# First attention's scores: from split bf16 rows to fp32 on four 32-row tiles, with the causal mask on GpSimd

## The chip, the cores and the metric

The kernel runs on the 8 cores of one Trainium2 chip. Every core works on its own sequence of 512 tokens and they exchange nothing. The metric is the device time in microseconds of the slowest core: 197.11 us, the median of three runs (196.72 to 197.11).

## The reference, cut to what matters

The input is 8 sequences of 512 tokens with 128 features. A layer norm is followed by a causal attention of 16 heads of 8 features with rotated queries and keys and a bias that falls with distance, then come two layers of a windowed attention with an MLP. The change is in the first attention alone.

```python
q_rot, k_rot = _rotate(q, cos, sin), _rotate(k, cos, sin)       # 16 heads of 8
scores = einsum('bhqd,bhkd->bhqk', q_rot, k_rot) / sqrt(8)
scores = scores - |i - j| / xi * e_g                            # decay bias
scores = where(tril, scores, -inf)
attn = softmax(scores); out = einsum('bhqk,bhkd->bhqd', attn, v); out @ Wo.T
```

Where the mask lets a score through, i >= j, so the bias is a sum of a term of the query and a term of the key; both are carried as extra rows of the score product.

## The kernel before, in words

One core holds its 512 tokens in four blocks of 128. The program has three stages.

**The start.** SP's queue (SyncE) issues every load. ScalarE and VectorE make the cosines and sines of the angles, TensorE projects to q, k and v, and VectorE rotates (`rot`). Each rotated value is split in three bf16 parts (`part`, by ScalarE copies and VectorE subtractions), and `pack` (L415) lays the parts out by DMA as 96 rows of `q_both` (in the memory named pT) and `kP`, plus 12 rows for the decay. `q_of_par` (L422) multiplies by 0 or 1 so that a pair of heads can share the rows of `kP`.

**The core of the attention.** Scores are computed twice. `a_scores` (L1002) computes queries by keys, 40 slots (`S_SLOTS`) in a ring of three PSUM banks; `a_maxima` (L814) takes the negated maxima of rows on VectorE, `a_max_parts` splits them in three bf16 parts, `a_max_turn` (L1035) transposes them, ScalarE copies them to `mT`, and SP's queue lays them in as three more rows of qP. Then `a_scores_t` (L1045) computes keys by queries with the maximum already subtracted, 48 units in three other banks; ScalarE takes the exponentials into `pT` (L626), and `a_values` (L1066) multiplies by the values, with one column tile of TensorE for each head of a group of four. Each block on the diagonal gets a mask of -1e30 by a second matmul (L1020, L1061). A head has four matmuls of scores, of 512, 384, 256 and 128 columns, and as many of scores_t. The order of all this on TensorE is `CORE`, a sort by hand-set times. Engines run their own lists in order and meet by semaphores.

**The rest.** A projection by `awo`, and four jobs (two layers by two halves) of the windowed attention and MLP, in the order of the table `STEP`. It takes the span from 79.7 us on.

Of the kernel before, what the change touches and what calls it, by code (L numbers as in the profile page):

```python
# [12 lines left out]
F32 = mybir.dt.float32  # L13
BF16 = mybir.dt.bfloat16
# [24 lines left out]
Q_PARTS, K_PARTS = (2, 1, 0, 0, 0, 1), (0, 0, 0, 1, 2, 1)  # L39
SEG_ROWS = 2 * AD  # L40
DECAY_ROW = len(Q_PARTS) * SEG_ROWS
MAX_ROW = DECAY_ROW + 12
ROWS = MAX_ROW + 3
DEC_ROWS = 2 * 2 * 3 * PAIRS
BF16_ONES = 1.0019378662109375
# [11 lines left out]
S_SLOTS = [slot for h in range(0, AH, 2)  # L57
           for slot in (((h, 3, 0),), ((h + 1, 3, 0),), ((h, 2, 0), (h, 0, 384)), ((h + 1, 2, 0), (h + 1, 0, 384)),
                        ((h, 1, 0), (h + 1, 1, 256)))]
S_PAIR = len(S_SLOTS) // PAIRS  # L60
S_GROUP = len(S_SLOTS) // GROUPS

MAX_PIECES = [(0, 1), (1, 1)] + [(2 * g, 2) for g in range(1, GROUPS)]
S_REDUCES = [1 if slot[0][1] == 1 else len(slot) for slot in S_SLOTS]
S_MAXIMA = [sum(S_REDUCES[:n + 1]) for n in range(len(S_SLOTS))]
# [3 lines left out]

S_PACE, S_LATER = 4.74, (0, 0, 0.5, 1.6)  # L70
ST_PACE, ST_START = 4.13, (74.9, 144.1, 190.8, 246.1)
VALUES_AT = {0: 34.0, 1: 51.9, 3: 62.0, 2: 68.7}
TURN_MAX, TURN_OUT = (46.0, 59.7, 110.2, 159.5, 206.8), (214.8, 263.8, 275.6, 354.0)

MAX_COPY, OUT_COPY = (0, 0, 9, 16, 28), (17, 30, 41, 48)
MAX_PARTS, NORMALIZE = ((4, 4, 4, 5), (9, 9, 9, 10), (19, 19, 19, 20), (29, 29, 29, 30), (39, 39, 39, 39)), (40, 40, 40, 40)

def core_order():  # L80

    work = [(S_PACE * n + S_LATER[n // S_GROUP], ("scores", n, 0)) for n in range(len(S_SLOTS))]
    for g in range(GROUPS):
        work += [(ST_START[g] + ST_PACE * n, ("scores_t", ST_UNITS * g + n, 0)) for n in range(ST_UNITS)]
        work += [(ST_START[g] + VALUES_AT[j], ("values", g, j)) for j in (0, 1, 3, 2)]
        work += [(TURN_OUT[g], ("out", g, 0))]
    work += [(TURN_MAX[i], ("max", i, 0)) for i in range(len(MAX_PIECES))]
    return [what for _, what in sorted(work, key=lambda w: w[0])]

CORE = core_order()

MISC = [what[:2] for what in CORE if what[0] in ("max", "out")]

# [57 lines left out]
def build(nc, d, out):  # L152
    with ExitStack() as ctx:
# [8 lines left out]
        masks = sb("masks", [P, 4, P])  # L162
        causal = sb("causal", [P, 2, P], BF16)
# [10 lines left out]
        angle_in = sb("angle_in", [P, TOK + 5])  # L174
# [3 lines left out]
        dec_in = sb("dec_in", [DEC_ROWS, TOK + 5])  # L178
        dec = sb("dec", [DEC_ROWS, 6])
        dec_c = sb("dec_c", [DEC_ROWS, 2, TOK])  # L180
        dec_part = sb("dec_part", [DEC_ROWS, 3, TOK], BF16)
# [10 lines left out]
        part = sb("part", [P, 2, 3, TOK], BF16)  # L192
        qP = sb("qP", [P, 2, PAIRS, TOK], BF16)
        kP = sb("kP", [P, PAIRS, TOK], BF16)
        negm = sb("negm", [P, NT, 2, PAIRS])
        negm_r = sb("negm_r", [P, NT, 2, PAIRS])
        negm_p = sb("negm_p", [P, PAIRS * NT * 2 * 3], BF16)
        mT = sb("mT", [12, 2, TOK], BF16)
# [4 lines left out]
        before_pT = pT_flat[:, 0:13 * TOK].rearrange("p (n t) -> p n t", t=TOK)  # L203
        q_both = pT_flat[:, 13 * TOK:17 * TOK].bitcast(BF16).rearrange("p (a t) -> p a t", t=TOK)
        theta, prod, rot, rest = before_pT[:, 0:5], before_pT[:, 5:9], before_pT[:, 9:11], before_pT[:, 11:13]
# [19 lines left out]
        gT = part[:, 0, 0:2, :].rearrange("p n t -> p (n t)").bitcast(F32)  # L225

        after_kP = kP[:].bitcast(F32)
# [27 lines left out]
        front_in = sem("front_in")  # L255
        mats_in = sem("mats_in")
        masks_in = sem("masks_in")
# [9 lines left out]
        q_decay_in = sem("q_decay_in")  # L267
        k_decay_in = sem("k_decay_in")
# [10 lines left out]
        a_hi = sem("a_hi")  # L279
        a_rest = sem("a_rest")  # L280
        a_mid = sem("a_mid")
        a_lo = sem("a_lo")
        a_q_packed = sem("a_q_packed")
        a_q_packed_low = sem("a_q_packed_low")
        a_k_packed = sem("a_k_packed")
        a_k_packed_mid = sem("a_k_packed_mid")
        a_q_par = sem("a_q_par", 2)
        a_q_par_later = sem("a_q_par_later", 2 * (GROUPS - 1))
        a_filled = sem("a_filled")
        a_v = sem("a_v")  # L290
        a_s = sem("a_s")
        a_max = sem("a_max")
        a_maxparts = sem("a_maxparts")
# [4 lines left out]
        a_exp = sem("a_exp")  # L298
        a_pv = sem("a_pv")
# [47 lines left out]
        y_out = sem("y_out")  # L347

        N_FRONT, N_MATS, N_MASKS, N_LAYER = 16, 16, 48, 16 * (5 + 6 * LAYERS)
        N_FILLS = 9  # L350
        N_TABLES = 6 * LAYERS
        N_Q_PACKED = 16 * (3 + 2)
        N_K_PACKED = 16 * (3 + 1)
        N_K_PACKED_MID = 16 * 2
# [86 lines left out]
        def _(sp):  # L441
# [20 lines left out]
            for l in range(LAYERS):  # L462
# [3 lines left out]
                if l < LAYERS - 1:  # L466
                    load_mlp(l)
# [888 lines left out]
```

## Time and profile before

| what | us |
|---|---|
| runs, median (range) | 197.11 (196.72 to 197.11) |
| the profiled execution's own time | 197.32 |
| its span, slowest core (core 1) | 195.5 |
| spans of all cores | 193.2 to 195.5 |
| first matmul of `a_scores` | starts 32.80 |
| last transpose of the attention's output (L1084) | ends about 79.7 |
| busy: PE 173.0, PEld 119.4, DVE 130.4, ACT 121.6, POOL 44.5 | |

PE is TensorE's matmuls and PEld its weight loads, DVE is VectorE, ACT ScalarE, POOL GpSimd, SPq the queue of SyncE that issues DMAs. An fp32 matmul leaves two records of each kind in the trace, a bf16 one leaves one.

### The profile page before, as it was taken

Reading aid. Unit: us, or ns where it says so; the run is one execution under the profiler, and the core shown is the slowest. Engines: PE = TensorE matmul, PEld = TensorE weight load, DVE = VectorE, ACT = ScalarE, POOL = GpSimd, SP = SyncE. Lnnn points to the kernel's source line nnn. Section 1 sums busy time; section 2 is a strip of 40 time slices with the busy share of each in tenths; the row PEclk is TensorE's granted clock in tenths of the full one; section 3 lists DMA queues with packets and bytes.
Section 4 is the critical chain, followed back from the end, with each engine's and each line's share of the span. In section 5 each row is a group of like instructions: output and inputs, shape, how many; then the busy total and the mean of one; then the engine's idle time right before and its main releaser. Section 6 shows DMA issues by size and latency. Waiting matters only on the chain.

```text
span 195.5 us, 4035 instructions; the slowest of 8 cores (193.2 to 195.5 us)
## 1 busy us (share of the span) xinstructions
PE 173.0 (88%) x1568; PEld 119.4 (61%) x1568; DVE 130.4 (67%) x295; ACT 121.6 (62%) x233; POOL 44.5 (23%) x52
## 2 busy tenths in 40 slices
PE   7679902779999999899989999999998999999994
PEld 7448901436465545685856577655776557767882
DVE  6599503999997202208989977789686896877032
ACT  2283405729367877265577657987697676796363
POOL 4000780001900000003910580006800059000000
PEclk9999995899999999999999999999999999999999
DMA  5999980003000000000300003000040000300000
GB/s 108 282 289 278 190 158 22 2 1 112 3 5 3 3 3 0 0 3 0 82 27 3 2 3 82 3 0 3 0 110 3 3 0 0 83 4 30 0 0 27
DMA packets 6928, 9.42 MB, mean 48 GB/s; under 512 B 1156, under 2 KB 4926, under 8 KB 6910
## 3 DMA queue, kind: packets, MB, share of 16 engines
q1 hardware_dynamic: 6766, 8.78, 17.8%
q0 software_dynamic: 144, 0.39, 1.1%
q8 instruction: 12, 0.20, 0.5%
q14 instruction: 6, 0.05, 0.1%
HBM read 5.32 MB, written 0.26 MB: 29 GB/s over the span
## 4 chain that ended last, share of the span: by engine, by line
PE 56%; DVE 17%; ACT 12%; DMA 7%; SPq 3%; issue 3%; DVEq 0%; ACTq 0%
PE ps L967 7%; PE ps L1204 7%; PE ps L1076 5%; PE ps L1059 5%; DMA pT<-dec_part 4%; PE ps L1138 4%; PE ps L1160 4%; DVE negm L824 4%; PE ps L1018 4%; PE ps L984 3%; SPq L420 3%; DMA angle_in<-in_angle 3%; PE ps L1184 3%; PE ps L1190 2%; PE ps L1061 2%
## 5 line engine op out<-in xcount | busy, mean ns | idle before, releaser
L536 POOL TENSOR_TENSOR pT<-pT 128x512 f32<-128x512 f32 x16 | 20.3, 1271 | 83.0 <-DVE pT L932 78.3
L984 PEld LDWEIGHTS ps<-mean_w 128*128 128x128 f32 x208 | 26.6, 201 | 3.4 <-issue 2.2
L984 PE MATMUL ps<-mean_w 128*128 128x128 f32 x208 | 27.3, 286 | 1.0 <-POOL eps L508 1.0
L626 ACT ACTIVATE pT<-ps 128x512 f32<-128x512 f32 (+1 forms) x48 | 22.6, 524 | 7.8 <-PE ps L1061 7.2
L1018 PE MATMUL ps<-kP,qP 108*128 108x384 bf16 (+2 forms) x64 | 17.5, 323 | 9.3 <-DVE qP L425 7.9
L967 PE MATMUL ps<-mats,pT 128*128 128x128 f32 x160 | 25.1, 281 | 0.2 <-DVE pT L884 0.2
L967 PEld LDWEIGHTS ps<-mats,pT 128*128 128x128 f32 x160 | 17.6, 140 | 8.9 <-DVE pT L884 2.5
L824 DVE TENSOR_REDUCE negm<-ps 128x1 f32<-128x512 f32 (+2 forms) x48 | 21.5, 504 | 2.3 <-PE ps L1020 2.3
L1204 PE MATMUL ps<-wqkv,hT 128*128 128x512 f32 x32 | 17.1, 620 | 1.5 <-ACT hT L651 1.0
L1018 PEld LDWEIGHTS ps<-kP,qP 108*128 108x128 bf16 x64 | 6.6, 104 | 16.8 <-issue 9.4
L1059 PE MATMUL ps<-qP,kP 111*128 111x384 bf16 (+2 forms) x64 | 16.0, 301 | 0.0
L682 ACT ACTIVATE pT<-ps 128x512 f32<-128x512 f32 x16 | 9.6, 598 | 7.0 <-PE ps L1204 6.8
L920 DVE TENSOR_REDUCE ss<-pT 128x8 f32<-128x512 f32 x16 | 10.8, 678 | 3.8 <-ACT pT L682 3.8
L1138 PEld LDWEIGHTS ps<-v_cross,pT 128*64 128x64 f32 x128 | 8.6, 137 | 7.3 <-ACT pT L714 4.9
L1020 PE MATMUL ps<-causal,ident_b 128*128 128x128 bf16 x64 | 12.8, 231 | 0.0
L714 ACT COPY pT<-ps 128x512 f32<-128x512 f32 x16 | 9.3, 582 | 5.2 <-PE ps L967 5.2
L1061 PE MATMUL ps<-causal,ident_b 128*128 128x128 bf16 x64 | 12.2, 220 | 0.0
L932 DVE TENSOR_TENSOR pT<-ps,f_rot 128x256 f32<-128x256 f32 x32 | 11.9, 415 | 0.0
L952 DVE TENSOR_TENSOR pT<-ps,nm 128x512 f32<-128x512 f32 x16 | 11.1, 691 | 1.2 <-PE ps L967 0.7
L425 ACT ACTIVATE qP<-pT,angle_in 108x1024 bf16<-108x1024 bf16 x6 | 6.3, 1135 | 8.7 <-DMA pT<-dec_part 8.7
L1076 PE MATMUL ps<-pT,vA 128*32 128x512 f32 (+3 forms) x128 | 11.5, 443 | 0.0
L1184 PE MATMUL ps<-oP,w 128*128 128x256 f32 (+1 forms) x48 | 11.1, 381 | 0.0
(145 smaller groups left out, 344.3 us busy)
## 6 DMA issues: line engine op xcount, KB each, us to landing
v_cross<-v_own SPq DMA_DIRECT2D x6, 260.0 KB, 3.5
wqkv<-in_wqkv SPq DMA_DIRECT2D x2, 512.0 KB
w<-in_w SPq DMA_DIRECT2D x2, 341.0 KB
pT<-part SPq DMA_DIRECT2D x5, 128.0 KB, 5.9
rope<-in_rope SPq DMA_DIRECT2D x1, 512.0 KB
wqkv<-in_wqkv SPq DMA_DIRECT2D x2, 256.0 KB
wo<-in_wo SPq DMA_DIRECT2D x2, 256.0 KB
kP<-part SPq DMA_DIRECT2D x4, 128.0 KB, 7.2
```

What stands on the lines that cost most here:

```text
L536: pool.tensor_tensor(r[:, u, :], t1[:, u % 2, :], t2[:, u % 2, :], ALU.add).then_inc(f_rope, 1)
L626: act.activation(pT[:, g % 2, head, col:col + w], ps[:, ST_BANK0 + m % ST_BANKS, 0:w], ACT.Exp).then_inc(a_exp, 1)
L824: dve.tensor_reduce(negm[:, t, h % 2, h // 2:h // 2 + 1], bank[:, off:off + P * (t + 1)], AX.X, ALU.max, negate=True).then_inc(a_max, 1)
L967: last = pe.transpose(bank[:, P * t:P * t + P], src(t), ident)
L984: pe.matmul(ps[:, bank, 0:P], mean_w[:], mean_w[:], start=True, stop=True)
L1018: pe.matmul(bank[:, off:off + P * (t + 1)], qP[0:MAX_ROW, h % 2, h // 2, P * t:P * t + P], kP[0:MAX_ROW, h // 2, 0:P * (t + 1)], start=Tru ...
L1059: pe.matmul(bank[:, off:off + w], kP[0:ROWS, h // 2, P * j:P * j + P], qP[0:ROWS, h % 2, h // 2, P * j:TOK], start=(c == 0), stop=False, s ...
L1061: last = pe.matmul(bank[:, off:off + P], ident_b[:], causal[:, 1, :], start=False, stop=True, skip_group_check=True)
L1076: last = pe.matmul(ps[32 * hh:32 * hh + 32, PV_BANK, P * j:TOK], vA[:, j, GROUP * g + hh, :], pT[:, g % 2, hh, col:col + w], start=(j == 0 ...
L1138: pe.matmul(ps[0:64, output_bank(j, w), cols], pTf[:, w % 2, c, 0:64], v_cross[:, HT * half + i, h, :], start=True, stop=True, skip_group_ ...
L1184: pe.matmul(bank[0:w], w1[:, layer, c0:c0 + w], nT[:, half_cols(j)], start=True, stop=True, skip_group_check=True).then_inc(f_w1, 1)
L1204: pe.matmul(ps[:, BANKS_QK[u % 2], :], hT[:, P * t:P * t + P], wqkv[:, layer, CH * P * kind:CH * P * (kind + 1)], start=True, stop=True).t ...
```

## The change

The scores of the first attention are no longer taken from bf16 parts. `qP` and `kP` are fp32, and a head has 8 rows, one or two of decay and one for the maximum: `ROWS_S` = 10 or `ROWS_ST` = 11 rows, placed at partition 0, 32, 64 or 96, so that a head's matmuls run on one 32-row tile of TensorE (`tile_of`: heads 0, 1, 2, 3 of each group on tiles 0, 2, 1, 3). `part`, `q_both`, `a_remainder`, `a_lowest`, `a_max_parts` and `q_of_par` go. The mask of `a_scores` becomes four matmuls of 32 columns on the head's own tile; the mask of `a_scores_t` goes, and GpSimd sets the masked values of `pT` to zero after the exponential (`a_keep_causal`), for which `a_values` now waits. `a_scores` has 48 slots, six per pair of heads. Positions are made on GpSimd by an iota; loads are issued in another order, with the second layer's behind the first maxima. The warming matmuls ahead of the scores go from 35 to 14. The order of the core comes from a table of numbers, `ATT`, of which a line is shown.

```diff
+def tile_of(h):
+    return 2 * (h % 2) + h // 2 % 2
+ATT = {
+    "scores": (9, 39, 69, 206, 267, 333, 408, 442, 505, 605, 666, 732, 808, 841, 935, 1005, 1065, 1137, 1207, 1267,
...
-        qP = sb("qP", [P, 2, PAIRS, TOK], BF16)
-        kP = sb("kP", [P, PAIRS, TOK], BF16)
+        qP = sb("qP", [P, GROUPS, TOK])
+        kP = sb("kP", [P, GROUPS, TOK])
...
+        def spread(queue, side):
+            queue.wait_ge(a_rot, side + 1)
+            for h in range(GROUP):
+                par, odd = h % 2, h // 2
+                queue.dma_start((qP, kP)[side][tile_rows(h, AD), :, :],
+                                rot[WIN * par + odd:WIN * par + WIN:2, side, :]).then_inc(a_spread, 16)
+        def tile_rows(h, n):
+            return slice(TILE * tile_of(h), TILE * tile_of(h) + n)
...
+            pool.iota(pos[:], pattern=[[1, TOK]], base=0, channel_multiplier=0,
+                      allow_small_or_imprecise_dtypes=True).then_inc(pos_made, 1)
             pool.memset(eps[:, 0:1], LN_EPS).then_inc(fills, 1)
...
+            def a_keep_causal(m):
...
+                pool.wait_ge(a_exp, m + 1)
+                pool.affine_select(own, own, pattern=[[0, count], [1, P]], compare_op=ALU.is_ge, fill=0.0, base=0,
+                                   channel_multiplier=-1).then_inc(a_causal, 1)
...
+            dve.wait_ge(pos_made, 1)
+            dve.tensor_scalar(angle, pos[:], angle_in[:, 4:5], gate[:, 2:3], ALU.mult, ALU.mult).then_inc(steps, 1)
...
+            def causal_mask(bank, off, h, s):
+                rows = tile_rows(h, SUB)
+                for a in range(P // SUB):
+                    last = pe.matmul(bank[:, off + SUB * a:off + SUB * a + SUB], causal[rows, a, s, :], ident_b[rows, rows],
+                                     start=False, stop=True, skip_group_check=True)
+                return last
...
                 for h, t, off in S_SLOTS[n]:
-                    pe.matmul(bank[:, off:off + P * (t + 1)], qP[0:MAX_ROW, h % 2, h // 2, P * t:P * t + P],
-                              kP[0:MAX_ROW, h // 2, 0:P * (t + 1)], start=True, stop=False, skip_group_check=True)
-                    last = pe.matmul(bank[:, off + P * t:off + P * t + P], ident_b[:], causal[:, 0, :],
-                                     start=False, stop=True, skip_group_check=True)
+                    rows = tile_rows(h, ROWS_S)
+                    pe.matmul(bank[:, off:off + P * (t + 1)], qP[rows, g, P * t:P * t + P], kP[rows, g, 0:P * (t + 1)],
+                              start=True, stop=False, skip_group_check=True)
+                    last = causal_mask(bank, off + P * t, h, 1)
...
-            keep_warm(35)
+            keep_warm(14)
...
-                    pe.matmul(bank[:, off:off + w], kP[0:ROWS, h // 2, P * j:P * j + P],
-                              qP[0:ROWS, h % 2, h // 2, P * j:TOK], start=(c == 0), stop=False, skip_group_check=True)
-                    last = pe.matmul(bank[:, off:off + P], ident_b[:], causal[:, 1, :], start=False, stop=True,
-                                     skip_group_check=True)
+                    rows = tile_rows(h, ROWS_ST)
+                    last = pe.matmul(bank[:, off:off + w], kP[rows, g, P * j:P * j + P], qP[rows, g, P * j:TOK],
+                                     start=True, stop=True, skip_group_check=True)
...
-                pe.wait_ge(a_exp, ST_UNITS * g + last_unit + 1)
+                pe.wait_ge(a_causal, ST_UNITS * g + last_unit + 1)
```

On TensorE, where the first transposed scores enter (pair 2 of the heads in `a_scores`, heads 0 and 1 in `a_scores_t`), the program before has these rows; `kP,qP` is a matmul of `a_scores`, `qP,kP` one of `a_scores_t`, `causal` a mask.

```order
63 L1018 MATMUL ps<-kP,qP 128x512 [waits a_max]
64 L1020 MATMUL ps<-causal,ident_b 128x128
65 L1059 MATMUL ps<-qP,kP 128x512 [waits a_max_in0]
66 L1061 MATMUL ps<-causal,ident_b 128x128
67 L1018 MATMUL ps<-kP,qP 128x512 [waits a_max]
68 L1020 MATMUL ps<-causal,ident_b 128x128
69 L1059 MATMUL ps<-qP,kP 128x512
70 L1061 MATMUL ps<-causal,ident_b 128x128
```

At the same place the changed program has these:

```order
44 L972 MATMUL ps<-kP,qP 128x512
45 L954 MATMUL ps<-ident_b,causal 128x32 x4
46 L993 MATMUL ps<-mats,negm 8x128
47 L1013 MATMUL ps<-qP,kP 128x512
48 L972 MATMUL ps<-kP,qP 128x384
49 L954 MATMUL ps<-ident_b,causal 128x32 x4
50 L972 MATMUL ps<-kP,qP 128x128
51 L954 MATMUL ps<-ident_b,causal 128x32 x4
52 L1013 MATMUL ps<-qP,kP 128x512
```

Row 47 is head 0 on tile 0, row 44 is head 5 on tile 2, rows 48 and 50 are head 4 on tile 0, and row 52 is head 1 on tile 2: the heads that alternate here, in both kinds of product, are those of tiles 0 and 2. The one mask of 128 columns is now four of 32.

On SP's queue, from the last loads of the first layer to the first maxima, the program before has:

```order
15 L465 DMA wo<-in_wo 128x4x128
16 L454 DMA w<-in_w 128x682
17 L455 DMA w<-in_w 128x2x128
18 L457 DMA w<-in_w 85x128
19 L463 DMA wqkv<-in_wqkv 128x1024
20 L464 DMA wqkv<-in_wqkv 128x512
21 L465 DMA wo<-in_wo 128x4x128
22 L420 DMA pT<-part 16x8x512 x5
23 L420 DMA kP<-part 16x8x512 x3
24 L475 DMA pT<-dec_part 6x8x512
25 L476 DMA kP<-dec_part 6x8x512
26 L420 DMA kP<-part 16x8x512
```

and the changed one, whose rows ahead of these hold 26 loads in place of 22 (four small ones of `dec_in`, four of the masks):

```order
18 L455 DMA wo<-in_wo 128x4x128
19 L465 DMA qP<-dec_c 4x4x512
20 L466 DMA kP<-dec_c 4x4x512
21 L416 DMA qP<-pT 8x4x512 x4
22 L416 DMA kP<-pT 8x4x512 x4
23 L447 DMA w<-in_w 128x682
```

Six loads have moved behind the rows of q and k, of which SP's queue issues eight DMAs and two of decay where SP and GpSimd issued twelve and two.

At the head of GpSimd's queue the changed program has these rows (before, the row marked ISA stood ahead of the first table product of L522, behind all memsets):

```order
6 L501 MEMSET mean_w 128x128
7 L502 ISA
8 L502 IOTA pos 128x512
9 L504 MEMSET eps 128x1
10 L505 MEMSET eps 128x1
11 L506 MEMSET vA 128x2048
```

VectorE's first angle product now stands behind the iota, and ScalarE's logarithm of the variance behind the memset of eps, which follows it.

## Rows read from the trace of the kernel before

**Rows 1.** The page: span, and the clock granted to TensorE in 40 slices.

```profile
span 195.5 us, 4035 instructions; the slowest of 8 cores (193.2 to 195.5 us)
...
PEclk9999995899999999999999999999999999999999
```

**Rows 2.** Stages: PE, PEld, DVE, ACT, POOL busy, granted clock, DMA share, GB/s.

```profile
16.60:32.80 16.20, 8.28 (x76) 8.11 (x74) 6.29 (x11) 4.92 (x8) 7.78 (x7) 0.88 0.79 168
32.80:43.90 11.10, 8.93 (x61) 4.75 (x62) 10.16 (x29) 6.21 (x7) 0.00 (x0) 0.86 0.00 1
43.90:79.70 35.80, 35.09 (x363) 19.70 (x363) 20.18 (x55) 25.70 (x55) 6.09 (x12) 1.00 0.06 17
```

**Rows 3.** The chain that ended last, at the start: start us, us, what.

```profile
7.70 0.50 DVE pT L745
...
16.65 0.65 SPq L420
...
22.75 8.61 DMA pT<-dec_part
...
31.55 0.90 DVE qP L425 x2
...
32.80 0.58 PE ps L1018
```

**Rows 4.** SP's queue by time: the first and the twentieth issue.

```profile
0.75 0.38 SPq L442 DMA_DIRECT2D xT<-in_x  x1
...
11.63 0.47 SPq L463 DMA_DIRECT2D wqkv<-in_wqkv  x1
```

**Rows 5.** DMA issues: KB each, median us from issue to landing.

```profile
v_cross<-v_own SPq DMA_DIRECT2D x6, 260.0 KB, 3.5
...
kP<-part SPq DMA_DIRECT2D x4, 128.0 KB, 7.2
...
out<-sq SPq DMA_DIRECT2D x2, 128.0 KB, 1.7
```

**Rows 6.** The same chain in the core: bf16 scores and masks, then the values.

```profile
46.31 0.22 PE ps L1059
46.53 0.06 PE ps L1061
...
47.14 0.17 PE ps L1059
47.36 0.06 PE ps L1059
...
48.44 0.11 PE ps L1059
...
48.61 0.99 PE ps L1076 x8
...
51.87 0.78 PE ps L1076 x8
...
53.44 0.35 PE ps L1076 x8
...
54.23 0.57 PE ps L1076 x8
```

**Rows 7.** The same chain in the jobs: 16 tiled fp32 matmuls, one of 512 columns.

```profile
98.79 0.87 PE ps L1248 x32
...
131.52 0.86 PE ps L1214 x2
```

**Rows 8.** Instructions by time: the warming matmuls ahead of the scores; a maximum.

```profile
16.89 7.98 PE L984 MATMUL ps<-mean_w 128*128 128x128 f32 x70
...
37.28 0.68 DVE L824 TENSOR_REDUCE negm<-ps 128x1 f32<-128x512 f32 x1
37.88 0.16 DVE L841 TENSOR_TENSOR negm_p<-negm_r,negm_p 128x8 bf16<-128x8 f32 x1
```

**Rows 9.** Groups of GpSimd: busy us, mean ns, idle before, releaser.

```profile
L525 POOL TENSOR_TENSOR f_rot<-rope,qkscale 128x128 f32<-128x128 f32 x8 | 3.5, 449 | 0.0
...
L522 POOL TENSOR_TENSOR f_rot<-rope,qkscale 128x256 f32<-128x256 f32 x4 | 2.9, 717 | 19.7 <-DMA w<-in_w 19.7
```

More of the change, by code:

```diff
@@ L55 @@
 UNIT_ORDER = [(0, 0), (0, 1), (1, 0), (1, 1), (0, 2), (0, 3), (1, 2), (1, 3), (2, 0), (2, 1), (2, 2), (2, 3)]
-S_SLOTS = [slot for h in range(0, AH, 2)
-           for slot in (((h, 3, 0),), ((h + 1, 3, 0),), ((h, 2, 0), (h, 0, 384)), ((h + 1, 2, 0), (h + 1, 0, 384)),
-                        ((h, 1, 0), (h + 1, 1, 256)))]
+S_SLOTS = [tuple((2 * pair + par, t, off) for t, off in tiles)
+           for pair in range(PAIRS) for tiles in (((3, 0),), ((2, 0), (0, 384)), ((1, 0),)) for par in range(2)]
@@ L71 @@
[L71 to L88, printed above, removed]
@@ L98, with core_steps @@
+def core_steps(*names):
+    return [(name, n) for _, name, n in sorted((k, name, n) for name in names for n, k in enumerate(ATT[name]))]
+MISC = core_steps("turn_max", "out")
 HALF = TOK // 2
@@ L526, in _ @@
                                            sc[:, :, b], ALU.mult).then_inc(layer_tables, 1)
+            def a_keep_causal(m):
+                g, n = divmod(m, ST_UNITS)
+                one, head = UNIT_ORDER[n]
+                _, col, w = PASS[one]
+                count = len(PASS[one][0])
+                own = pT[:, g % 2, head, col:PT_COLS if count == 2 else col + P].rearrange("p (n c) -> p n c", n=count)[:, :, 0:P]
+                pool.wait_ge(a_exp, m + 1)
+                pool.affine_select(own, own, pattern=[[0, count], [1, P]], compare_op=ALU.is_ge, fill=0.0, base=0,
+                                   channel_multiplier=-1).then_inc(a_causal, 1)
+            for m in range(ST_UNITS * GROUPS):
+                a_keep_causal(m)
             def step(j, k):
@@ L805, in _ @@
-            dve.wait_ge(dec_steps, 4)
-            dve.scalar_tensor_tensor(dec_part[:, 2], dec_part[:, 1], dec_in[:, TOK + 4:TOK + 5], dec_c[:, 1],
-                                     ALU.mult, ALU.add).then_inc(dec_steps, 1)
-            a_lowest(1)
-            for par in range(2):
-                if par == 0:
-                    wait_q_packed(dve)
-                q_of_par(dve.tensor_scalar_mul, 0, par, a_q_par)
+            for side in range(2):
+                a_products(side)
+                a_rotated(side)
@@ L1029, in misc_free @@
                     kind, g = MISC[n - 1]
[L1030 removed]
+                    if kind == "turn_max":
                         pe.wait_ge(a_maxT_sb, g + 1)
@@ L1035, in a_max_turn @@
             def a_max_turn(i):
-                rows = 6 * MAX_PIECES[i][1]
-                pe.wait_ge(a_maxparts, 4 * (i + 1))
-                misc_free(("max", i))
-                for t in range(NT):
-                    last = pe.matmul(ps[0:rows, MISC_BANK, P * t:P * t + P],
-                                     max_parts(i)[:, t].rearrange("p a m h -> p (a m h)"), ident_b[:], start=True, stop=True)
-                last.then_inc(a_maxT, 1)
+                first, n = MAX_PIECES[i]
+                pe.wait_ge(a_max, S_MAXIMA[S_PAIR * (first + n) - 1])
+                misc_free(("turn_max", i))
+                pe.matmul(ps[0:2 * n * NT, MISC_BANK, 0:P],
+                          negm[:, 2 * first:2 * (first + n), :].rearrange("p h t -> p (h t)"), ident,
+                          start=True, stop=True).then_inc(a_maxT, 1)
             def a_scores_t(m):
```

342 lines of the change are left out of this document (137 added, 205 removed).

## The prediction

> **What bounds the kernel now.** I read the page first: a span of 195.5 us on the slowest core, and TensorE's granted clock full but for one stretch, the slices from 29.3 to 39.1 us, where the page shows 5 and 8 tenths [rows 1]. The profiled execution's own time is 197.3 us, 1.8 us more than its span and 0.2 us over the median of 197.1, so what I add to or take from the span I add to 197.3, and take 0.2 off at the end.
>
> The stages come next, since busy shares over a whole span mix them [rows 2]. From 16.6 to 32.8 us no engine is busy for more than 8.3 of 16.2 us, while the DMA engines are at 0.79: this stretch waits for transfers. From 32.8 to 43.9 us VectorE is busy 10.16 of 11.1 us, and TensorE waits for the maxima. From 43.9 to 79.7 us TensorE is busy 35.1 of 35.8 us and VectorE only 20.2: the core of the attention is TensorE's. The jobs after it are not touched, and I move them as a block.
>
> The chain says what the first stretch waits for [rows 3]: from 16.65 us on SP's queue issues the packing, its last DMA but two is under way for 8.61 us, `q_of_par` takes 0.90 us, and the first scores start at 32.80. The reader should see that almost half of this is one queue issuing and the rest transfers that land late: 7.2 us for 128 KB, where a store in a quiet stretch lands in 1.7 us [rows 5].
>
> In the core the chain is TensorE after TensorE [rows 6], so its prices are the distance from one start to the next, not the 0.2 to 0.4 us of a record. A bf16 matmul of 512, 384, 256 and 128 columns costs 0.22, 0.17, 0.11 and 0.06 us, a mask 0.06 us, the values' four sections 0.99, 0.78, 0.35 and 0.57 us.
>
> **The start of the scores.** SP issued its first 20 DMAs between 0.75 and 11.63 us, 0.57 us apart [rows 4]. The changed queue has 26 loads, two DMAs of decay and eight of q and k ahead of the first scores, so the 36th is issued at 0.75 + 35 x 0.57 = 20.7 us. It moves 64 KB. The nearest rows land in 3.5 us (260 KB, in a quiet part) and 1.7 us, or in 7.2 us beside the weights as now [rows 5]. Six weight loads (1.5 MB) no longer stand ahead of it, so I take 3.5 us: 24.2 us, with 0.2 for the matmul's own start 24.4 us in place of 32.8, a gain of 8.4 us. The bounds are 22.6 and 28.1 us, gains of 10.2 and 4.7.
>
> Against it stands the head of GpSimd's queue. The angles' first product, at 7.70 us in the chain [rows 3], now also waits for an iota that stands behind a row marked ISA, and so does the memset of eps. No row prices either: the ISA row now stands where GpSimd is idle for 19.7 us waiting for a load [rows 9], so it costs something between 0 and 19.7 us. The bottom is plausible, since rotated k is needed only when SP comes to it, at 0.75 + 32 x 0.57 = 19.0 us; a start of the angles some 2 us later than now would still be covered. I put 1.0 us for it, nearer to nothing than to 19.7 because of that cover and because the angles no longer wait for a load of 517 columns. Net gain at the start: 7.4 us.
>
> **The core on TensorE.** Before, a head costs 0.22 + 0.17 + 0.11 + 0.06 and four masks of 0.06, 0.80 us, in each of the two products: 16 x 2 x 0.80 = 25.6 us of the 46.9 us from 32.8 to 79.7. The values are 4 x 2.69 = 10.8 us. The remaining 10.5 us are transposes, drains, the waits for maxima at the beginning and the slower clock there.
>
> After, every matmul of scores is fp32. One of 512 columns holds the whole array for 0.86 us, in two records [rows 7], against 0.22 in bf16. A tile is no faster: 16 matmuls of 128 columns would be 16 x 0.215 = 3.4 us one after another and take 0.87 us on four tiles, four at a time. So the same factor of four is lost in each matmul and is to be won back by having four tiles at work. A head has 1280 columns, so 2.15 us on its tile for the scores, 2.15 for the transposed ones, and 16 small masks. For a mask of 32 columns I have the 0.06 us of one of 128 columns, whose weights are as wide [rows 6]; below that 0.015 if columns count alone, above it 0.114, what a record of fp32 matmul with 128-wide weights takes in the warming run (7.98 us for 70) [rows 8]. I take 0.06, being the same dtype and weights: 0.96 us a head. A head is 5.26 us of its tile.
>
> How many tiles are at work is what decides, and the order shown above answers it: while `a_scores` is at heads 4 and 5, `a_scores_t` is at heads 0 and 1, and all four sit on tiles 0 and 2. The next pairs are all on tiles 1 and 3. Each product waits within its own kind (a slot for the maximum three slots back, a unit for the exponential three units back), so the program does not run a pair ahead. I therefore count two tiles at a time: 8 pairs x 5.26 = 42.1 us in place of 25.6, **16.5 us more**. At the very beginning some of this lies beside VectorE's maxima, which take 0.60 us apiece from start to start there [rows 8]; I take no credit for it, since the waits for the mask on GpSimd go the other way.
>
> **Edits counted at nothing.** GpSimd's selects: 16 of 256 and 32 of 128 elements. Its own rows of this size are 717 and 449 ns with two inputs [rows 9], so at most 16 x 0.72 + 32 x 0.45 = 26 us in a core of over 45; the cover is that values are placed a unit or two behind their exponential. If it is gone, 16 waits of 0.45 us make 7 us; what is queued behind a waiting section of values on TensorE is every later score. VectorE loses 20 small operations and gets eight maxima more, and has 15 us to spare in TensorE's stage [rows 2]. The warming run of 14 matmuls takes 28/70 of 7.98 us, 3.2, and ends near 20 us in place of 24.9 [rows 8], which leaves TensorE some 4 us without work where it has 8 now: the clock was down into the first scores before [rows 2] and may be again, so I count no difference. The second layer's loads move behind the first maxima and have 45 us to land.
>
> **Sum.** 197.3 - 7.4 + 16.5 = 206.4 us for the profiled kind of execution, 206.2 beside the median; I say 206.
>
> **The rivals.** *All four tiles at work.* If the two kinds of product fall out of step, so that one is on tiles 0 and 2 while the other is on 1 and 3, the 42.1 us become 21.1 and the core is 4.5 us shorter, not longer: 197.3 - 7.4 - 4.5 = 185.4 us. For it: the 3.9 tiles at a time of the jobs [rows 7]. Against it: the order puts the same tiles side by side. The point from which it decides is plain: the pairs must average under 4.1 us (25.6 + 7.4 over eight) where I count 5.26, and the kernel is faster. Partial overlap ends between 186 and 196.
>
> *One tile at a time in `a_scores`.* A matmul whose tile is taken may hold back those behind it. Each slot ends in four masks on its own tile, so the next slot could begin only with the last of them: 16 x (2.15 + 0.96) = 49.8 us for the scores, and half of the 34.4 us of the transposed ones beside them or beside each other: 67.0 in place of 25.6, less 7.4: 231 us. The 32 records in 0.87 us speak against it, if the two records of one matmul are queued one behind the other: the second then waits for its tile without holding back the next tile's first. They don't show it for a row of six instructions on one tile. The Trainium skill ("TensorE: Matmul & The Clock Gate", Part 3, "The mechanism") says that matmuls start and end strictly in program order, only weight loads being pulled ahead. Taken by its letter, that is this rival, 231 us instead of 206.
>
> *The change's prologue costs instead of gaining.* The ISA row and iota hold the angles by 10 us more: start no earlier than before, 213.8 us.
>
> *Masks at 0.114 us.* 0.86 us more a pair, 213 us; at 0.015, 0.72 less a pair, 200.4.
>
> **How the numbers follow.** Two tiles at a time: 0.55, with its own range of 200 to 213 from the masks' bounds and the start's. Four tiles or near it: 0.20, of which I give 0.12 to times under 190. One at a time: 0.15. The prologue's loss, or the waits for GpSimd in full: 0.10, up to 214. The range takes in all but the ends: from 190 to 216. A measurement of this kernel can tell about 0.2% from no change. Faster by more than that: 0.18; within it: 0.02; slower: 0.80.
>
> **What would show it.** The first matmul of `a_scores` starts at 24.4 us (22.6 to 28.1). The stage from it to the last transpose is 63 us rather than 47. In it matmuls of two tiles overlap and of four seldom; VectorE waits for scores through most of it, where now it is busy 10.2 of 11.1 us at the start. The chain goes through the scores and their masks on TensorE. The jobs take 108.5 us as now. I am wrong if the core stays near 47 us, if scores start after 30 us, or if the chain lies on GpSimd.

## The result, and the profile after

The changed kernel takes 288.56 us (median of 4 runs, 288.33 to 288.85), the kernel before 197.11 (196.72 to 197.37): a ratio of 1.4643, 95% interval 1.4614 to 1.4671. The forecast was 206 us with a range to 216. It is slower, as forecast, but by 91 us instead of 9. In some executions, whatever the kernel, the cores of one die run longer at a lower granted clock: ratios leave these out, as does the time of the run with 55 warming matmuls (such an execution took 301.9 us), and as the one with two-byte tiles has no others, its cores are told apart below.

The page after, against [rows 1]: the span, the busy row of TensorE and the granted clock in 40 slices of 7.2 us.

```profile
span 286.6 us, 4467 instructions; the slowest of 8 cores (282.4 to 286.6 us)
...
PE   7860999999999999999999999989999998999996
...
PEclk9996555555555555555555559999999999999999
```

Before, two slices stood below full clock. Now 21 do, from about 23 to 173 us. Half is 1.2 of the 2.4 GHz. In the first of the 21, TensorE is idle ahead of the scores; in the other 20 its own row is at 9 all the while. The stages, as [rows 2]:

```profile
16.60:28.05 11.45, 2.48 (x23) 2.31 (x22) 0.19 (x1) 1.31 (x2) 6.05 (x12) 0.78 0.70 150
28.05:40.00 11.95, 11.95 (x50) 5.79 (x51) 3.74 (x8) 0.00 (x0) 0.00 (x0) 0.50 0.01 3
40.00:100.00 60.00, 60.00 (x292) 31.38 (x291) 17.09 (x36) 7.56 (x16) 4.25 (x13) 0.50 0.09 27
100.00:167.50 67.50, 67.50 (x326) 30.94 (x323) 10.64 (x26) 19.54 (x41) 11.51 (x35) 0.50 0.00 1
167.50:180.00 12.50, 11.79 (x61) 9.83 (x58) 2.15 (x7) 5.06 (x12) 0.00 (x0) 0.77 0.00 0
180.00:286.00 106.00, 98.82 (x966) 70.31 (x964) 79.32 (x175) 72.89 (x141) 28.20 (x24) 1.00 0.08 22
```

TensorE is busy 60.00 of 60.00 us at clock 0.50, VectorE 17 and ScalarE 8. The jobs, at the end, are as they were. The groups of the core (28.05 to 167.5 us) say the same: VectorE waits 91.1 us for scores, ScalarE 73.0.

```profile
L972 PE MATMUL ps<-kP,qP 10*128 10x512 f32 (+3 forms) x128 | 84.7, 807 | 9.0 <-DMA kP<-pT 9.0
L1013 PE MATMUL ps<-qP,kP 11*128 11x512 f32 (+3 forms) x128 | 63.0, 794 | 0.0
...
L795 DVE TENSOR_REDUCE negm<-ps 128x1 f32<-128x384 f32 (+2 forms) x64 | 29.9, 488 | 91.1 <-PE ps L954 91.1
...
L623 ACT ACTIVATE pT<-ps 128x512 f32<-128x512 f32 (+1 forms) x48 | 24.2, 524 | 73.0 <-PE ps L1013 73.0
...
L1028 PE MATMUL ps<-pT,vA 128*32 128x512 f32 (+3 forms) x128 | 20.3, 741 | 0.0
```

The start, in the chain, against [rows 3] and [rows 4]: SP's last packing issue and what follows.

```profile
19.35 0.61 SPq L416
20.00 7.91 DMA kP<-pT
27.92 0.14 issue
28.05 2.04 PE ps L972 x2
```

From the first scores to the end of the last values' matmul (I call this the core) it was 45.5 us before (32.80 to 78.30) and is 139.5 now (28.05 to 167.53). So of the 91.1 us between the two spans the start gives back 4.75, the core takes 94.0, and the rest, 1.9, is behind it, where the transposes still run at half clock until 173 us.

How the scores follow one another is read from the instructions by time, as [rows 8]: start, us, line, shape, how many.

```profile
28.05 2.04 PE L972 MATMUL ps<-kP,qP 10*128 10x512 f32 x2 [8.98 <-DMA kP<-pT]
29.89 0.23 PE L954 MATMUL ps<-ident_b,causal 32*128 32x32 bf16 x1
29.90 1.22 PE L972 MATMUL ps<-kP,qP 10*128 10x512 f32 x1
29.96 0.24 PE L954 MATMUL ps<-ident_b,causal 32*128 32x32 bf16 x3
30.91 1.06 PE L972 MATMUL ps<-kP,qP 10*128 10x512 f32 x1
31.77 0.23 PE L954 MATMUL ps<-ident_b,causal 32*128 32x32 bf16 x1
31.77 1.00 PE L972 MATMUL ps<-kP,qP 10*128 10x384 f32 x1
...
33.21 0.31 PE L954 MATMUL ps<-ident_b,causal 32*128 32x32 bf16 x4
33.37 0.77 PE L972 MATMUL ps<-kP,qP 10*128 10x128 f32 x2
```

Head 0 is on tile 0, head 1 on tile 2. Head 1 could have started with head 0 at 28.05. It starts at 29.90, just behind the first of head 0's masks, which lie on tile 0 too and begin only when head 0's second record is nearly done. No two slots of `a_scores` overlap in these rows. Further on, where a transposed unit stands behind the masks with the next slot behind it, those two start together:

```profile
95.91 0.23 PE L954 MATMUL ps<-ident_b,causal 32*128 32x32 bf16 x1
95.92 1.22 PE L1013 MATMUL ps<-qP,kP 11*128 11x512 f32 x1
95.93 1.00 PE L972 MATMUL ps<-kP,qP 10*128 10x384 f32 x1
```

Two theories follow. A: the scores occupy few of the 128 rows, and that lets the clock fall, however full the record is. C: a mask whose tile is taken holds all that is behind it in the program.

The gap ahead of the scores is no new thing: TensorE is idle there for 9.0 us, by the first of these rows, where it was idle for 7.9 before. In both kernels the scores begin at half clock. Before, the clock was full again by 39 us; now it never comes back while scores run.

### The profile page after: what moved, and what is told of

The parts are those of the page before. It is cut to its first block, busy times and chain, and to the rows that moved or that the text cites. A ratio compares the mean times of both kernels' runs of the same rounds, so it can differ in the third digit from the quotient of the medians.

```text
span 286.6 us, 4467 instructions; the slowest of 8 cores (282.4 to 286.6 us)
## 1 busy us (share of the span) xinstructions
PE 266.8 (93%) x1774; PEld 161.0 (56%) x1774; DVE 125.7 (44%) x272; ACT 114.5 (40%) x224; POOL 55.3 (19%) x99
## 4 chain that ended last, share of the span: by engine, by line
PE 69%; ACT 9%; issue 7%; SPq 6%; DVE 6%; DMA 3%; ACTq 0%
PE ps L972 17%; PE ps L1013 16%; PE ps L1028 7%; PE ps L915 6%; PE ps L1156 4%; DMA kP<-pT 3%; PE ps L1090 3%; PE ps L1112 3%; PE ps L932 2%; PE ps L954 2%; PE ps L1136 2%; SPq L416 2%; PE ps L1200 1%; PE ps L993 1%; PE ps L1142 1%
## 5 line engine op out<-in xcount | busy, mean ns | idle before, releaser
L972 PE MATMUL ps<-kP,qP 10*128 10x512 f32 (+3 forms) x128 | 84.7, 807 | 9.0 <-DMA kP<-pT 9.0
L795 DVE TENSOR_REDUCE negm<-ps 128x1 f32<-128x384 f32 (+2 forms) x64 | 29.9, 488 | 91.1 <-PE ps L954 91.1
L1013 PE MATMUL ps<-qP,kP 11*128 11x512 f32 (+3 forms) x128 | 63.0, 794 | 0.0
L972 PEld LDWEIGHTS ps<-kP,qP 10*128 10x128 f32 x128 | 32.6, 308 | 16.2 <-issue 12.8
L954 PEld LDWEIGHTS ps<-ident_b,causal 32*128 32x128 bf16 x256 | 22.1, 123 | 33.6 <-issue 30.8
L537 POOL TENSOR_SCALAR_AFFINE_SELECT pT<-pT 128x128 f32<-128x128 f32 (+1 forms) x48 | 15.8, 330 | 127.1 <-ACT pT L623 126.9
L1013 PEld LDWEIGHTS ps<-qP,kP 11*128 11x128 f32 x128 | 27.1, 313 | 18.5 <-issue 13.4
L932 PE MATMUL ps<-mean_w 128*128 128x128 f32 x166 | 23.5, 295 | 1.1 <-POOL mean_w L501 1.1
L1028 PE MATMUL ps<-pT,vA 128*32 128x512 f32 (+3 forms) x128 | 20.3, 741 | 0.0
L954 PE MATMUL ps<-ident_b,causal 32*128 32x32 bf16 x256 | 19.8, 194 | 0.0
```

Of the source, the lines that this page charges most:

```text
L537: pool.affine_select(own, own, pattern=[[0, count], [1, P]], compare_op=ALU.is_ge, fill=0.0, base=0, channel_multiplier=-1).then_inc(a_cau ...
L795: dve.tensor_reduce(negm[:, h, t:t + 1], ps[:, n % S_BANKS, off:off + P * (t + 1)], AX.X, ALU.max, negate=True).then_inc(a_max, 1)
L932: pe.matmul(ps[:, bank, 0:P], mean_w[:], mean_w[:], start=True, stop=True)
L954: last = pe.matmul(bank[:, off + SUB * a:off + SUB * a + SUB], causal[rows, a, s, :], ident_b[rows, rows], start=False, stop=True, skip_gr ...
L972: pe.matmul(bank[:, off:off + P * (t + 1)], qP[rows, g, P * t:P * t + P], kP[rows, g, 0:P * (t + 1)], start=True, stop=False, skip_group_c ...
L1013: last = pe.matmul(bank[:, off:off + w], kP[rows, g, P * j:P * j + P], qP[rows, g, P * j:TOK], start=True, stop=True, skip_group_check=True)
```

## The experiments

Each run with a ratio was timed in five rounds beside the kernel before. The others were executed once, unless more is said, beside the kernel before with medians of 196.2 to 196.9 us; they are read by their traces and by differences far above the noise.

**Rows of the array.** The changed kernel with one line changed in each product (here and in the runs of 32 and 64 rows the maxima's rows also go to a buffer of their own, and here and with 64 rows qP and kP are filled with 0.01).

```
-                    rows = tile_rows(h, ROWS_S)
+                    rows = slice(0, P)
```

> The changed kernel, but every fp32 matmul of the scores (both kinds) contracts over all 128 rows of TensorE instead of 10 or 11 rows of one tile, with the same columns; the maxima's rows go to another buffer. It computes sums over four heads, so its output is another one. Theory A (the granted clock stays at half because the scores use few of the 128 rows): the clock is 1.0 in the core; no two matmuls overlap, so 32 heads' passes of 1280 columns at 0.86 us for 512 are 69 us, with values, masks, maxima and weight loads some 95 us, and 28 + 95 + 110 gives 225 to 240 us. Rival B (it is the fp32 work itself that holds the clock down, whatever its height): 0.5 in the core and over 320 us.

265.83 us. The page's clock row of its slowest core, then the stretches at either level:

```profile
PEclk9998555899999999999999999999999999999999
```

```profile
28.80:46.00 17.20, 17.16 (x61) 6.89 (x62) 4.43 (x10) 0.00 (x0) 0.00 (x0) 0.50 0.01 3
48.00:147.00 99.00, 98.79 (x600) 50.01 (x600) 26.34 (x60) 27.89 (x57) 15.80 (x48) 1.00 0.06 17
```

The same fp32 columns, no overlap at all, and 23 us less than the changed kernel. The clock came back at another moment on each core, at 30 us on core 4 (span 255.3) and at 47.8 on this one (264.1), and then stayed full on all eight. That late return is only a part of what lies above my number: on core 4, at full clock almost from its start, the core still took 111.5 us and not 95, and here 118.0. I had put matmuls and small masks too low. B, that fp32 does it, falls.

This run also has its 256 small masks on 32-row tiles, so work on a tile between matmuls of full height doesn't bring the clock down, nor does the change from one height to the other.

```
-                    rows = tile_rows(h, ROWS_S)
+                    rows = tile_rows(h, TILE)
```

> The changed kernel, but each scores' matmul contracts over all 32 rows of its tile instead of 10 or 11; the maxima's rows go to another buffer, so the maxima are not subtracted and the unused rows add a constant. Theory A as far as it goes: a tile of 32 rows is still a quarter of the array; 0.5 in the core and 288 us as with 10. Rival F (only the 10 rows are too few, a full tile would do): 1.0 in the core and 215 to 240 us.

287.18 us, as theory A said; over the core:

```profile
27.00:166.00 139.00, 138.97 (x664) 68.11 (x664) 31.51 (x70) 27.13 (x57) 15.77 (x48) 0.50 0.04 13
```

```
-                    rows = tile_rows(h, ROWS_S)
+                    rows = slice(64 * (h % 2), 64 * (h % 2) + 64)
```

> The changed kernel with each scores' matmul over 64 rows, those of two tiles (sums over two heads, maxima's rows in another buffer), between the run with 32 rows (287 us, clock 0.5) and that with 128 (266 us, clock back to 1.0 after 2 to 20 us of core). Theory A (a matter of rows at work): either level can come; if 64 rows hold the clock up, 230 to 268 us, if not, 280 to 290 us. Rival H (128 rows brought the clock back only because no two matmuls could overlap there): here neighbours of different parity still overlap, so 0.5 and 280 to 290 us.

295.62 us, and what no theory had said: spans from 260.6 to 293.9 us on the eight cores, by when each one's clock returned. On six cores it rose to full, fell to half and rose again. The clock rows of the other two, 2 and 6:

```profile
PEclk9998555555579999999999999999999999999999
```

```profile
PEclk9995555555555555556659999999999999999999
```

Why so unevenly, no run shows. At half clock this run is slower than the changed kernel (core 6), so neither range of theory A held, only its sense: 64 rows lie between 32, where on no core the clock returned before the last values, and 128, where all did and none fell again.

**The same in the kernel before, in bf16.** Both products over 32 rows (of the 108 or 111 that the computation needs), nothing else touched:

```
-                    pe.matmul(bank[:, off:off + P * (t + 1)], qP[0:MAX_ROW, h % 2, h // 2, P * t:P * t + P],
+                    pe.matmul(bank[:, off:off + P * (t + 1)], qP[0:32, h % 2, h // 2, P * t:P * t + P],
```

> The kernel before with both kinds of scores contracting over the first 32 of its 108 or 111 rows (the computation is cut to them), in bf16, its mask matmuls of 128 rows left as they are. Theory A (TensorE's clock goes by how much of the array works, so it falls for few rows in any kernel): the clock is below 1.0 over much of the core, whose 45.5 us grow by 10 to 40 us: 207 to 235 us. Rival G (fp32 or the change's other parts are needed for the fall, or the masks' 128 rows keep it up): 1.0 in the core and 195 to 198 us.

253.59 us, more than I gave it. Its core takes 100.5 us instead of 45.5, and its clock stays at half (on cores 4 and 5 until 127 us); its stretch on the slowest core, and four of its instructions by time:

```profile
32.60:133.00 100.40, 100.40 (x416) 32.91 (x416) 33.38 (x82) 34.75 (x61) 6.07 (x12) 0.50 0.02 6
```

```profile
80.69 0.28 PE L1059 MATMUL ps<-qP,kP 32*128 32x128 bf16 x1
80.90 0.29 PE L1061 MATMUL ps<-causal,ident_b 128*128 128x128 bf16 x1
81.12 0.50 PE L1018 MATMUL ps<-kP,qP 32*128 32x384 bf16 x1
81.55 0.29 PE L1020 MATMUL ps<-causal,ident_b 128*128 128x128 bf16 x1
```

Fewer rows, no other work added, and 57 us slower. Rival G falls, and so does H of the run before: here, and in the changed kernel's first slots, no two matmuls of scores overlap and the clock is down all the same.

Not all of it is the clock. A 128-column step takes 0.21 us here where [rows 6] have 0.06, a factor of 3.5 of which the clock explains 2. The rest goes with heights of 32 and 128 in turn, where before they were 108 or 111 and 128; why that is dearer no run shows. If the whole core went by a factor of 2, it would be 50.2 us at full clock: by that estimate the turns are 5 of the 55 us, and the clock is 50.

One thing no run separates: in every run with few rows, these rows also lie on one row tile of TensorE. Whether it is the rows or the tile, scores on nothing else let the clock fall.

**Entering at full clock.** 55 warming matmuls instead of 14, then 85.

```
-            keep_warm(14)
+            keep_warm(55)
```

> The changed kernel with 55 warming matmuls instead of 14 ahead of the first scores, so that TensorE is busy nearly up to them and its clock is full when they begin. Theory A (the scores on 10 or 11 rows let the clock fall): it falls some us after the first scores and stays at half, within 5 us of 288. Rival E (only the idle 5 to 9 us ahead of the scores made it fall, and full from there it would stay): 1.0 in the core, 210 to 240 us.

290.0 us. On its slowest core, core 4, a gap of 2.1 us had stayed open ahead of the scores, and the clock was 0.5 from 31 us on. Cores 0, 3 and 7 had no gap at all, and their clock fell at about 32 us too.

> The changed kernel with 85 warming matmuls ahead of the first scores. With 55 of them TensorE was idle for 2.1 us behind the last, and the clock fell at 31.1 us; at 0.114 us each, 85 end near 31.5 us, behind the last load, so that no gap is left. Theory A (scores of 10 rows let the clock fall by themselves): full at the first score, half a few us later and to the end of the core; 288 to 296 us. Rival E (the gap made it fall): 1.0 through the core, 215 to 240 us.

292.74 us. A warming matmul is two records of 0.114 us each, so 85 of them last until the first score at 35.02 us and leave no gap. Core 0, stretches:

```profile
28.00:35.00 7.00, 7.00 (x64) 6.90 (x62) 0.00 (x0) 0.00 (x0) 0.00 (x0) 1.00 0.01 2
35.00:40.00 5.00, 5.00 (x44) 2.90 (x44) 2.57 (x5) 0.00 (x0) 0.00 (x0) 1.00 0.00 0
42.00:60.00 18.00, 18.00 (x78) 8.63 (x77) 5.12 (x10) 1.10 (x3) 0.29 (x1) 0.50 0.11 36
60.00:172.00 112.00, 111.29 (x552) 54.88 (x550) 23.18 (x54) 26.59 (x55) 15.48 (x47) 0.51 0.03 10
```

Full at the first score, half 5 us later on this core and 2 to 5 us later on the others, with TensorE busy throughout. E falls: the scores let the clock fall by themselves. This run also prices the clock: the first pair's six slots take 5.47 us at full clock (35.02 to 40.49), and 10.09 at half in the changed kernel (28.05 to 38.15), a factor of 1.84.

```profile
35.02 1.12 PE L972 MATMUL ps<-kP,qP 10*128 10x512 f32 x2
...
40.49 1.22 PE L972 MATMUL ps<-kP,qP 10*128 10x512 f32 x1
```

**Two bytes in the tiles.** qP, kP, rotated q and k, decay and maxima's rows in bf16, all rounded once.

> The changed kernel with qP, kP, the rotated q and k, the decay rows and the maxima's rows in 2 bytes: the same tiles, rows and order, one record for a matmul instead of two, rounded operands. Theory A (few rows keep the clock down): 0.5 in the core; 40960 columns at 1.2 GHz are 34 us, fp32 values at that clock some 17 us, masks and maxima 8, so a core of about 60 us and 198 to 210 us in all. Rival B (fp32 holds the clock down): 1.0 in the core, core about 40 us, 180 to 188 us.

200.96 us (3 executions, 200.91 to 201.16), in A's range and far above B's. On the slowest core, which is shown, the clock was 0.50 from 24 us to the end of the core at 79.9, 57.3 us for A's 60. On cores 3, 4, 5 and 7 it came back at about 69 us, among the last transposed scores and values, which is why the spans go from 193.5 to 198.8 us.

```profile
34.00:80.00 46.00, 45.59 (x409) 17.62 (x406) 19.48 (x50) 24.10 (x54) 15.23 (x46) 0.50 0.11 34
```

Its scores began at 22.59 us instead of 28.05. The last packing DMA, of 32 KB instead of 64, landed in 2.24 us instead of 7.91:

```profile
20.21 2.24 DMA kP<-pT
```

**The order.** The masks of two slots behind both slots' matmuls.

```
+                both = (n - 1, n)
...
+                    for m in both:
...
+                        pe.matmul(ps[:, m % S_BANKS, off:off + P * (t + 1)], qP[rows, h // GROUP, P * t:P * t + P],
...
+                    for m in both:
...
+                        last = causal_mask(ps[:, m % S_BANKS, :], off + P * t, h, 1)
```

> The changed kernel, but the first scores are issued for two slots (two heads, two tiles) at once: matmul of the one, matmul of the other, then the masks of both. Theory C (the masks, which need their own tile free and start in program order, hold the next slot's matmul until this slot's is done): pairs of slots overlap, 24 times some 1.4 us at half clock are saved, 250 to 260 us, the clock still 0.5. Rival D (row tiles share what feeds them and don't work at once whatever the order): within 3 us of 288.

268.16 us, less gained than theory C's 250 to 260. The core is 118.4 us instead of 139.5, and the first pair shows theory C whole:

```profile
28.28 2.08 PE L975 MATMUL ps<-kP,qP 10*128 10x512 f32 x4 [9.32 <-DMA kP<-pT]
30.12 0.32 PE L954 MATMUL ps<-ident_b,causal 32*128 32x32 bf16 x7
```

Four records of 512 columns in 1.84 us, where two took 1.85. D, that tiles don't work at once, falls. It was 21 us and not the 33 expected: some later pairs start their slots apart, which may be the second slot's wait for the maximum three slots back (three banks), but no run shows it.

> The changed kernel with masks after pairs of slots, and two bf16 matmuls of 128 rows by 128 columns ahead of each pair of slots and of each unit of transposed scores (into the bank that is written next, so without effect). Theory A, weak form (a little full-height work among the rest keeps the clock up): 1.0 in the core, 268 less half of the 120 us of core, 205 to 215 us. Rival (so small a share of full-height work doesn't count): 0.5 in the core, and 268 plus 72 times 2 by 0.1, 275 to 290 us.

350.52 us, outside both ranges, clock still 0.5. I had put the two 128-row matmuls behind the second slot's wait, so they stood between the two slots of a pair and not ahead of both: they use all 128 rows, and each pair ran one slot after the other again. As a test of whether a little full-height work holds the clock it says no. As a repair it costs 82 us.

**The queue, the positions, the select: parts of the change on the kernel before.** First the layers' weights queued behind the packing.

> The kernel before with one other part of the change: the layers' weights are queued behind the packing of q and k and the decay rows, not ahead of them. Theory: the last packing load's 8.61 us to land becomes 3 to 5 us, the scores begin 3 to 5 us earlier, and TensorE's clock has less time to fall: 192 to 194 us. Rival: the landing is long for another reason (many short rows), or the weights now stand in the way of the maxima's rows: 196 to 199 us.

198.29 us, ratio 1.0074 (1.0047 to 1.0101). The landing hardly shortened, 8.09 us for 8.61:

```profile
25.54 8.09 DMA kP<-part
33.83 0.58 PE ps L1018
```

Then the select in place of the transposed scores' masks, GpSimd's tables made as soon as their loads are in.

```
-                    last = pe.matmul(bank[:, off:off + P], ident_b[:], causal[:, 1, :], start=False, stop=True,
-                                     skip_group_check=True)
...
+                pool.affine_select(own, own, pattern=[[0, count], [1, P]], compare_op=ALU.is_ge, fill=0.0, base=0,
+                                   channel_multiplier=-1).then_inc(a_causal, 1)
```

> The kernel before with one part of the change: no mask matmuls in the transposed scores, the exponentials unmasked, GpSimd's select on the stored values ahead of the values' matmuls, and GpSimd's rotary tables made as soon as their own two loads are in. Theory: 64 matmuls of 128 columns go from TensorE's 46.9 us of core at 0.055 to 0.11 us each, 3.5 to 7 us, and TensorE is the bound there: 190 to 194 us. Rival: the values' matmuls then wait for the selects (0.3 us and two semaphores each) and the core stays as long: 196 to 199 us.

198.34 us, 1.0068 (1.0039 to 1.0097). In the rival's range, but by neither's mechanism: the core was 43.66 us instead of 45.49, so the masks were worth 1.8, but it began 3.4 us later in the mean of the cores. VectorE's two halves of qP took 3.70 us where [rows 3] have 0.90:

```profile
31.21 3.70 DVE L427 TENSOR_SCALAR qP<-pT,angle_in 108x1024 bf16<-108x1024 bf16 x2 [9.18 <-DMA pT<-dec_part]
```

GpSimd made its tables from 28.4 to 34.6 us, and on each of the eight cores the first of VectorE's two instructions took 2.9 to 6.0 us instead of 0.49: it started beside the tables and ended only while the last of them ran. The Trainium skill ("SBUF — State Buffer", "SBUF: two separate sides") calls the port pair that the two engines share an exclusive lock held for a whole instruction. The trace agrees that VectorE is held (3.11 us here), but it was held through several of GpSimd's instructions, of 0.4 to 0.7 us each, and not through one.

> The kernel before with the select and without the transposed scores' masks, as in the run of before with one part of the change, but GpSimd makes the rotary tables only after VectorE has made its two halves of qP. In that run one of those two took 3.11 us instead of 0.49 while GpSimd's tables ran (31.2 us), and the scores began about 2.6 us later. Theory: the 0.49 us come back, and the masks' gain shows: 192 to 196 us. Rival: what was lost came from the selects within the core, and the time stays at 198.

196.40 us, 0.9969 (0.9946 to 0.9993), between the two. The 0.49 us came back, yet the core grew from 43.66 to 44.6 us on most cores. The tables now lie beside the first maxima: there three small VectorE instructions, which split the maxima in parts, took 1.47 us on core 1 instead of 0.53, and this 0.94 us is what the core grew by.

> The kernel before with the select instead of the transposed scores' masks, the tables later, and the values' matmuls placed 5 units of its order (about 0.7 us) later. Without that TensorE waited 3.5 us in all for selects, in 12 waits, and of the 3.5 us of masks taken away only 0.4 us of core was left as gain. Theory: the order was written for values without a select; now those waits go: 193 to 195.5 us, 0.5 to 1.5% faster than before. Rival: the stretch is bound by ScalarE's and VectorE's turns (waits move to them): within 0.3% of the 0.9969 it had.

198.66 us, 1.0089 (1.0057 to 1.0122). Waits for selects fell from 3.5 to 1.7 us, waits of transposed scores for exponentials rose from 3.7 to 6.9 us, the core to some 46.7. The rival is right that the waits move, and the time got worse, which it had not said.

> The same as the one with the values later, and with the changed kernel's positions from an iota on GpSimd instead of a load of 512 columns. In the changed kernel the angles began at 6.05 instead of 7.70 us and the rotated k was there 1.6 us earlier. Theory: the packing loads and so the scores begin 1 to 1.6 us earlier, 192 to 194.5 us. Rival: the packing's issues wait for the queue, which is then still busy with the weights' loads, or for their landing: less than 0.5 us gained.

199.08 us, 1.0097 (1.0061 to 1.0132). On its slowest core the angles began at 7.08 us instead of 7.70 and the packing was issued about 1 us earlier, but the transfer that `q_of_par` waits for landed in 10.03 us instead of 8.61: nothing gained. With the run of the weights behind the packing it speaks for the packing's own traffic setting the start, and neither the weights nor the moment of issue.

> The kernel before with the select in place of the transposed scores' masks and GpSimd's tables made early, as in the first such run, and with the changed kernel's short fills (kT, hT, v_own and v_cross only where the fill is read), some 5 us less work on GpSimd ahead of the tables, so that they end near 29 us, before VectorE's halves of qP at 31. In the first such run the core took 43.66 us against 45.49 on every core of the kernel before but began 3.4 us later. Theory (the two meet on a shared resource): the start is back at 31 to 32.5 us and the core keeps its 1.8 us: 194.5 to 195.7 us, ratio 0.989 to 0.994. Rival (the late start was what shortened the core, since work had piled up on no engine but the clock or the maxima were ahead): 196 to 197 us.

194.66 us, **0.9888 (0.9857 to 0.9919)**: better than both kernels, and in the theory's range. GpSimd's tables now end at 28.9 us, VectorE's halves take 0.88, the core is 43.66.

```profile
28.04 0.85 POOL L530 TENSOR_TENSOR f_rot<-rope,qkscale 128x128 f32<-128x128 f32 x2
```

```profile
30.60 0.88 DVE L427 TENSOR_SCALAR qP<-pT,angle_in 108x1024 bf16<-108x1024 bf16 x2 [8.96 <-DMA pT<-dec_part]
```

> The same with 90 warming matmuls ahead of the first scores instead of 35, so that TensorE has hardly a gap before them and, with 108 rows at work in the scores, its clock should be full from the first one. Theory: the first 3 to 6 us of scores run at full clock and 0.5 to 1.5 us are gained on the run without: ratio 0.983 to 0.991. Rival: the first 11 us are VectorE's, which waits no less, and nothing is gained; or the last warming matmul stands in the way of the first scores.

199.96 us, 1.0169 (1.0127 to 1.0212). I had again taken 0.114 us for a warming matmul that takes 0.228: they ended between 35 and 37 us and held up the scores by 5 us. The core at full clock from its first instruction was 43.42 us, 0.24 less: in this kernel, where VectorE's maxima bound the first 11 us, the slow clock at the start costs next to nothing.

## Why the prediction was wrong

- **The clock is the step that failed.** "The clock was down into the first scores before and may be again, so I count no difference." I had read the dip [rows 1, 2] as a matter of idle time only, and asked whether the gap ahead of the scores grew or shrank (and put it at 4 us, where it was 9.0). The runs over 10 or 11, 32, 64 and 128 rows in fp32 show it, and so do those over 10 or 11 rows in bf16, over 32 in the kernel before, and with the scores entered at full clock. No rival of mine had it, and none reached 288 us. Estimated from the six slots at either level, as if the whole core went by their factor, 139.5 us of core would be 139.5 / 1.84 = 75.8 at full clock, so the clock costs 63.7 us of the 94.0. The Trainium skill ("TensorE: Matmul & The Clock Gate", Part 1, "What's actually happening") lets the ratio depend on how busy the engine has been; if so, the busy column is not that measure, as it stands at 60.00 of 60.00 us with 0.50 granted.
- **Two tiles at a time.** I gave "one tile at a time in `a_scores`" 0.15 and argued against it from 32 records in 0.87 us [rows 7]. It is what `a_scores` does, and the Trainium skill's rule of program order (the same page, Part 3, "The mechanism"), which I had cited as that rival, agrees with the rows at 28.05 to 31.77 us. The jobs' 16 matmuls go round the tiles with nothing behind a taken one but the next of their kind; four masks on one's own tile are another thing. Its price: 21.1 us at half clock by the run with the order mended, an estimated 11.5 at full by the same 1.84. The whole rival (231 us) was too dear for the order alone, as transposed units do pair up with their neighbours.
- **fp32 in pairs of tiles** came out near in sum, in part by luck. With the order mended the core is 118.4 / 1.84 = 64.3 us at full clock by that estimate, where I had 45.5 + 16.5 = 62.0. So the 94.0 us are 16.5 as forecast, 2.3 missed, 11.5 of order and 63.7 of clock. But two errors offset each other in it: the masks cost some 5 us less than I had (below), so the matmuls must cost some 7 us more than two tiles always at work would. And "slower" was right mostly for another reason than mine.
- **Masks** at 0.06 us were too dear: 33.21 to 33.37 us at half clock is 0.16 for four, and next to nothing where another tile's matmul follows (29.89 to 29.90). At full clock, at half of 0.16, sixteen are an estimated 0.32 us a head and not 0.96.
- **The start:** 28.05 us, not 24.4, at the very end of its bounds (28.1). The last issue was right (20.00 against 20.7), the landing wrong: 7.91 us, not 3.5. I took the weights in the queue for the cause of the long landing. With them behind the packing it was still 8.09 us in the kernel before, and with half the bytes in each DMA 2.24 in the changed one, so it is the packing's own bytes. The iota and the row marked ISA cost nothing where I put 1.0: the angles began at 6.05 us. A gain of 4.75 instead of 7.4.
- **At nothing:** rightly for GpSimd's selects in this kernel (330 ns each, beside 126.9 us in which GpSimd waits for exponentials) and for VectorE. In a kernel whose core isn't three times too long the same selects cost waits of 3.5 us, and the tables' place cost 3.4.
- **The jobs** stand as they did, at clock 1.00.

## What to carry to other kernels

Before putting work on row tiles, ask how few of the array's rows will work at a time, and for how long nothing else will run: here a TensorE that is busy in every record was granted half its clock for 140 us. Read the clock row beside the busy row. On tiles, let nothing that needs a taken tile stand ahead of what could start on a free one: masks go behind the matmuls of all tiles. And test a change in parts: of this one, the masks' move to GpSimd with the short fills is worth 1.1% on the kernel before, hidden in the whole change under a loss of 46%.

## What was not expected of the hardware

The clock's return under 128 rows of fp32 came after 3.5 us of unbroken work on core 4 (26.5 to 30.0) and after 19 on core 5 (28.8 to 47.8); under 64 rows after some 48 us on core 2 and not for good before 155 us on core 6. Entering the core at full clock gains 0.24 us with 108 rows at work, and with 10 rows the clock is half again 2 to 5 us later. A VectorE instruction of 0.49 us lasted up to 6.0 us beside a series of GpSimd's table products. A matmul of 32 rows alternating with one of 128 took 0.21 us for 128 columns at half clock. And the last of eight packing DMAs landed in 2.24 us where each holds 32 KB and in 7.91 where each holds 64.
